# Four unread TensorE products at the end of each of twenty steps of the first attention

## The chip, the core and the metric

The kernel runs on one core of one Trainium2 chip. The metric is device time in microseconds (us). A core has a tensor engine (TensorE, PE in the rows), a vector engine (VectorE, DVE), a scalar engine (ScalarE, ACT), GpSimd (POOL) and a queue that issues DMA transfers (SP). Each works through its own instructions in order and waits on semaphores.

## The reference

Two transformer blocks, each an attention and a layer of experts, over 8 sequences of 256 tokens with 128 features, all float32. Cut to what matters here:

```python
x = x + attention0(layernorm(x))      # 16 heads of 8, low-rank q and kv, RoPE, causal softmax
x = x + experts0(layernorm(x))        # softmax gate, best 2 of 8, GELU, a shared product, layernorm
x = x + attention1(layernorm(x))      # chunked linear attention with retrieval
x = x + experts1(layernorm(x))        # gate with bias, best 2 of 8, ReLU
```

```python
scores = jnp.einsum('bqhd,bkhd->bhqk', q, k) * scale
scores = jnp.where(causal, -jnp.inf, scores)
out = jnp.einsum('bhqk,bkhd->bqhd', softmax(scores), v)
probs = softmax(flat @ gate_W); topk_w, topk_idx = top_k(probs, 2)
```

## The kernel before

The program has four stages in a row: the first attention (to about 236 us in the profiled execution), the first experts, the second attention, the second experts. All loops are unrolled, and the order on each engine is written out by hand.

**The first attention** runs as a pipeline of 60 steps: `STEPS0` counts c from -2 to 12 and s from 0 to 3, and the text below numbers them u = 4c + s, from -8 to 51. A batch (one sequence) has four head groups, so head group p = 4b + g belongs to batch b = p // 4. In step u TensorE does, in this order: the score products for the row maxima of batch c (as long as c is below 8), the scores of head group u-5 (`prob_scores0`, lines 1568 and 1570), the weighing of head group u-6 (`weigh0`, lines 1594 and 1597), and then work that comes once in four steps: turning the attended rows (`turn_o`, line 1642), turning them back (`turn_back`, line 1651), the output product (`give_out0`, line 1659). Between scores and weighing lie ACT's exponentials (line 1282, three per head group) and POOL's causal mask (line 622). Step 31 is the last with maxima. From 32 on only the tail of the pipeline is left: scores until step 36, weighing until step 37, and the rest.

**Routing** for the experts is done within the same steps (`route_rows`), in four groups of batches: 0 to 2, 3 and 4, 5 and 6, and 7 (routing groups 0 to 3). For each: VectorE adds the attention to X (`residual0`, line 889) and norms the rows (line 921), TensorE transposes them (line 1488), ACT copies (line 1305), TensorE does the gate products (line 1502), VectorE stores them (line 935) and chooses two experts a token in some 12 small operations, the last of which writes `picked` (line 957). TensorE ranks the choices (lines 1514 to 1525), VectorE turns that into slots (`sloti`, line 974), and POOL scatters each tile of 128 rows to a buffer in HBM with two indirect DMAs (line 689). Groups 2 and 3 have 4 and 2 tiles, so 8 and 4 scatters. Group 2 is transposed in step 38, goes through the gates in step 39 and is ranked in step 42; group 3 in steps 42, 43 and 46. In a step, transposes come first, then gates, then ranks.

**The experts** wait until all rows have been scattered, then gather tiles of 128 rows (SP), transpose them (line 1698) and multiply (lines 1706 and 1715).

**The ring of banks.** PSUM has eight banks. Seven are a ring: `ring0()` lists every use in the order in which TensorE comes to it, and the n-th use takes bank n modulo 7. `take` lets TensorE wait until the use seven places earlier has been read:

```python
at = AT0[kind, b, k] - NRING
if at >= 0:
    if RING0[at][0] in ROUTING:
        pe.wait_ge(*routing_read(0, *RING0[at]))
    else:
        wait(pe, *read_of(*RING0[at]))
return bank0(kind, b, k)
```

Of the kernel before, what the change touches and what calls it, by code (L numbers as in the profile page):

```python
# [16 lines left out]
P = 128  # L17
B, S, D = 8, 256, 128
# [126 lines left out]
def build(nc, inp, out, last_stage=3):  # L145
    ctx = ExitStack()
    with ctx:
        def sb(name, shape, dt=F32):
            return ctx.enter_context(nc.sbuf_tensor(name, shape, dt))
# [23 lines left out]
        identb = sb("identb", [P, P], BF16)  # L173
        aboveb = sb("aboveb", [P, P], BF16)
# [173 lines left out]
        def wait(eng, name, b, k):  # L348

            sm, c, before = tables[-1][name]  # L350
            value = b * c + k
            if isinstance(value, int) and value <= 0:
                return
            eng.wait_ge(sm, value + before + 1)

        def signal(ins, name):
            ins.then_inc(tables[-1][name][0], 1)
# [11 lines left out]
        def inside(b):  # L369
            return 0 <= b < B  # L370
# [3 lines left out]
        def group(l, u):  # L374

            return FROM[l].get(u, -1)
# [8 lines left out]
        def routing_banks(l, u):  # L385

            q = group(l, u - 1)
            if q >= 0:
                yield from (("rT", q, n) for n in range(rT_banks(q)))
            q = group(l, u - 2)  # L390
            if q >= 0:
                yield from (("gate", q, n) for n in range(gate_banks(l, q)))
            q = group(l, u - 5)
            if q >= 0:
                yield ("rank", q, 0)
                if q == len(GROUPS) - 1:
                    yield ("count", q, 0)
# [4 lines left out]
        def rT_banks(q):  # L402
            return (size(q) + 3) // 4

        def gate_banks(l, q):
            return size(q) // 2 if l == 0 else 1

        def routing_read(l, kind, q, k):

            m = ms[l]  # L410
            if kind == "rT":
                return m["rT_copied"], sum(rT_banks(a) for a in range(q)) + k + 1 + 1
            if kind == "gate":
                return m["logits"], (2 if l == 0 else 1) * (sum(gate_banks(l, a) for a in range(q)) + k + 1) + 1
            if kind == "rank":
                return m["slotted"], 2 * q + 1 + 1
            return m["placed"], 1 + 1
# [3 lines left out]
        def ring0():  # L421

            for c, s in STEPS0:
                u = 4 * c + s
                for kind, n in (("max", 0), ("max", 1), ("max", 2), ("prob", 0), ("prob", 1), ("prob", 2)):
                    b, g = (c, s) if kind == "max" else divmod(u - 5, 4)
                    if inside(b):
                        yield (kind, b, 3 * g + n)
                if s == 0 and inside(c - 1):
                    yield from (("mTr", c - 1, n) for n in range(2))  # L430
                if s == 0 and inside(c - 3):
                    yield ("outp", c - 3, 0)
                if s == 1 and inside(c + 1):
                    yield from (("sel", c + 1, n) for n in range(3))
                if s == 1 and inside(c + 2):
                    yield ("xT", c + 2, 0)
                if s == 2 and inside(c - 2):
                    yield ("tok", c - 2, 0)
                if s == 2 and inside(c + 2):
                    yield from (("proj", c + 2, n) for n in range(3))  # L440
                if s == 3 and inside(c - 2):
                    yield ("onT", c - 2, 0)
                yield from routing_banks(0, u)

        RING0 = list(ring0())
        AT0 = {e: n for n, e in enumerate(RING0)}
# [3 lines left out]
        def read_of(kind, b, k):  # L450

            if kind == "sel":
                return ("keyed", b, 1) if k == 0 else ("stacked", b, k)
            if kind == "proj":
                return ("turned", b, k + 1) if k < 2 else ("v_copied", b, 1)
            return READ0[kind][0], b, k + 1

        def bank0(kind, b, k=0):
            return ps[:, AT0[kind, b, k] % NRING, :]
# [1000 lines left out]
        def _(pe):  # L1460
# [8 lines left out]
            def take(kind, b, k=0):  # L1469

                assert next(taken) == (kind, b, k)
                at = AT0[kind, b, k] - NRING
                if at >= 0:
                    if RING0[at][0] in ROUTING:
                        pe.wait_ge(*routing_read(0, *RING0[at]))
                    else:
                        wait(pe, *read_of(*RING0[at]))
                return bank0(kind, b, k)
# [49 lines left out]
            def route_rows(l, u, take):  # L1528

                if group(l, u - 1) >= 0:  # L1530
                    turn_rows(l, group(l, u - 1), take)
                if group(l, u - 2) >= 0:
                    gate_rows(l, group(l, u - 2), take)
                if group(l, u - 5) >= 0:
                    rank_rows(l, group(l, u - 5), take)
# [118 lines left out]
            def give_out0(b):  # L1654

                wait(pe, "onT_copied", b, 1)
                bank = take("outp", b)
                for t in range(2):
                    mm = pe.matmul(bank[:, t * P:(t + 1) * P], onT0[:, t * P:(t + 1) * P], wout[:], start=True, stop=True)
                signal(mm, "outp")  # L1660

            pe.wait_ge(w_copied, 2)
            pe.wait_ge(consts_cast, 5)
            for c, s in STEPS0:
                u = 4 * c + s
                for part in range(4):
                    if inside(c):
                        max_scores(c, s, part)
                    if 0 <= u - 5 < 4 * B and part < 3:
                        prob_scores0(u - 5, part)  # L1670
                if inside(c):
                    masks0(c, s)
                if s == 0 and inside(c - 1):
                    turn_max(c - 1)
                if 0 <= u - 6 < 4 * B:
                    weigh0(u - 6)
                if s == 0 and inside(c - 3):
                    give_out0(c - 3)
                if s == 1 and inside(c + 1):
                    spread0(c + 1)  # L1680
                if s == 1 and inside(c + 2):
                    turn_x0(c + 2)
                if s == 2 and inside(c - 2):
                    turn_o(c - 2)
                if s == 2 and inside(c + 2):
                    project0(c + 2)
                if s == 3 and inside(c - 2):
                    turn_back(c - 2)
                route_rows(0, u, take)
            assert next(taken, None) is None  # L1690

            def experts(l):
# [252 lines left out]
```

## Time and profile before

| | |
|---|---|
| runs | 697.03, 702.74, 701.58 us, median 701.58 |
| profiled execution | 701.46 us, span of its instructions 699.6 us |
| TensorE busy | 503.1 us of the span, 4454 matmul records |
| VectorE, ScalarE, GpSimd busy | 381.2, 273.1, 296.2 us |
| mean granted TensorE clock | 0.84 of full speed |

Times in the rows count from the span's start. A row of the timeline gives start, duration, engine, line, operation, output and inputs, how many are merged (x3), and in brackets how long the engine had been idle before and what released it. A float32 product appears as two records, so four transposes can read x4 to x8. The end of a matmul is modelled, and neighbours overlap. The granted clock is a share of 2.4 GHz: 1.00 is 2.4 GHz, 0.50 is 1.2 GHz.

### The profile page before, as it was taken

How to read it: one execution, taken by the hardware profiler on the slowest of the kernel's cores; microseconds unless marked ns; L12 is line 12 of the kernel's file. 1: busy time of each engine (PE TensorE's matmuls, PEld its weight loads, DVE VectorE, ACT ScalarE, POOL GpSimd, SP SyncE). 2: the span in 40 equal slices, each digit the busy share in tenths (PEclk: the TensorE clock that was granted, in tenths of full speed). 3: DMA queues.
4: the chain of work that ended last, by engine and by line, in shares of the span. 5: the costliest groups of instructions: out<-in, count | busy, mean ns of one | idle time of the engine just before them, and what ended most of it. 6: DMA issues, size and time to landing. Idle time of an engine off the chain costs nothing.

```text
span 699.6 us, 14032 instructions
## 1 busy us (share of the span) xinstructions
PE 503.1 (72%) x4454; PEld 404.1 (58%) x4454; DVE 381.2 (54%) x1179; ACT 273.1 (39%) x745; POOL 296.2 (42%) x399
## 2 busy tenths in 40 slices
PE   1598988887795149999104858899787941699990
PEld 0465655554453149999104746666565631599990
DVE  3367677876765613333497325465767665133333
ACT  0114455433352136676001324555454310466660
POOL 2223554432756574444100143454447555144441
PEclk9998799997887569999655759899999765799996
DMA  6995000000000112222699000000000001122216
GB/s 208 319 318 212 2 1 1 1 1 2 28 22 31 34 45 64 70 68 59 233 323 363 12 0 1 1 3 2 1 1 28 22 32 39 44 70 64 70 56 191
DMA packets 28440, 53.20 MB, mean 76 GB/s; under 512 B 4865, under 2 KB 24273, under 8 KB 27313
## 3 DMA queue, kind: packets, MB, share of 16 engines
q1 hardware_dynamic: 23824, 42.85, 19.0%
q0 software_dynamic: 4544, 9.45, 3.9%
q8 instruction: 39, 0.64, 0.4%
q14 instruction: 33, 0.26, 0.1%
HBM read 41.79 MB, written 29.81 MB: 102 GB/s over the span
## 4 chain that ended last, share of the span: by engine, by line
PE 54%; DVE 25%; issue 7%; POOL 6%; DMA 4%; ACT 2%; SPq 2%; POOLq 0%; DVEq 0%; ACTq 0%
PE ps L1715 11%; PE ps L1706 10%; DVE negm L855 4%; POOL xbuf L689 2%; PE ps L1817 2%; PE ps L1558 2%; PE ps L1628 2%; PE ps L1802 2%; DMA YB<-ybuf 1%; DVE rsc L921 1%; PE ps L1629 1%; PE ps L1778 1%; PE ps L1698 1%; PE ps L1828 1%; PE ps L1594 1%
## 5 line engine op out<-in xcount | busy, mean ns | idle before, releaser
L725 POOL DMA_INDIRECT ybuf<-yt,xg x78 | 75.2, 965 | 93.0 <-DVE yt L1043 81.8
L1351 ACT ACTIVATE probs<-ps,o 128x128 f32<-128x128 f32 x312 | 88.9, 368 | 48.8 <-PE ps L1706 48.8
L1706 PE MATMUL ps<-xgT,o 128*128 128x128 f32 x624 | 85.2, 281 | 2.0 <-issue 2.0
L1715 PE MATMUL ps<-w,probs 128*128 x624 | 86.2, 282 | 0.0
L855 DVE TENSOR_REDUCE negm<-ps 128x2 f32<-128x512 f32 (+1 forms) x96 | 60.3, 684 | 37.2 <-PE ps L1545 29.3
L1706 PEld LDWEIGHTS ps<-xgT,o 128*128 128x128 f32 x624 | 78.6, 198 | 2.6 <-issue 2.1
L689 POOL DMA_INDIRECT xbuf<-rsc,sloti x64 | 62.3, 973 | 36.4 <-DVE sloti L974 20.6
L1715 PEld LDWEIGHTS ps<-w,probs 128*128 128x128 f32 x624 | 75.8, 192 | 0.9
L622 POOL TENSOR_SCALAR_AFFINE_SELECT probs<-probs 128x512 f32<-128x512 f32 x64 | 39.3, 638 | 71.2 <-ACT probs L1282 70.7
L1037 DVE COPY o<-w 128x516 f32 x78 | 34.6, 444 | 63.5 <-issue 34.8
L1282 ACT ACTIVATE probs<-ps 128x512 f32<-128x512 f32 x96 | 51.3, 603 | 43.6 <-PE ps L1568 42.1
L766 POOL TENSOR_SCALAR_AFFINE_SELECT probs<-probs 128x512 f32<-128x512 f32 x64 | 39.3, 641 | 55.5 <-ACT probs L1414 55.2
L1043 DVE COPY yt<-ps 128x128 f32<-128x128 f32 x78 | 22.7, 291 | 66.4 <-PE ps L1715 47.9
L1698 PE MATMUL ps<-misc,xg 128*128 128x128 f32 x78 | 22.4, 287 | 34.0 <-DMA xg<-xbuf 34.0
L1414 ACT ACTIVATE probs<-ps 128x512 f32<-128x512 f32 x64 | 34.8, 599 | 16.7 <-PE ps L1778 16.7
L1181 DVE SCALAR_TENSOR_TENSOR X<-ps,GT,X 128x128 f32<-128x128 f32 x80 | 27.9, 349 | 17.4 <-PE ps L1817 15.4
L1736 PE MATMUL ps<-misc,YB 128*128 128x128 f32 x16 | 4.4, 381 | 41.6 <-DVE YB L1104 41.6
L1343 ACT ACTIVATE xgT<-ps 128x128 f32<-128x128 f32 x78 | 21.7, 278 | 31.9 <-PE ps L1698 31.9
L1802 PE MATMUL ps<-probs,vst 128*32 128x128 f32 x512 | 24.2, 292 | 11.1 <-POOL probs L766 10.7
L1698 PEld LDWEIGHTS ps<-misc,xg 128*128 128x128 f32 x78 | 11.5, 147 | 34.7 <-issue 32.9
L738 POOL MEMSET vst<- 128x1536 f32 x3 | 4.1, 1377 | 61.3 <-DVE mv L1086 32.8
L1736 PEld LDWEIGHTS ps<-misc,YB 128*128 128x128 f32 x16 | 2.9, 231 | 41.9 <-issue 41.7
(269 smaller groups left out, 1143.9 us busy)
## 6 DMA issues: line engine op xcount, KB each, us to landing
xbuf<-in_c_pads SPq DMA_DIRECT2D x16, 1122.0 KB, 18.5
xg<-xbuf SPq DMA_DIRECT2D x78, 66.0 KB
w<-in_w SPq DMA_DIRECT2D x2, 2064.0 KB
w<-in_w SPq DMA_DIRECT2D x2, 2048.0 KB
YB<-ybuf SPq DMA_DIRECT2D x8, 512.0 KB, 5.6
ybuf<-yt,xg POOLq DMA_INDIRECT x78
X<-in_x SPq DMA_DIRECT2D x4, 256.0 KB, 3.6
probs<-in_c_sel SPq DMA_DIRECT2D x2, 512.0 KB, 6.6
```

What stands on the lines that cost most here:

```text
L622: last = pool.affine_select(out=diag, in_=diag, compare_op=ALU.is_ge, fill=0.0, base=0, pattern=[[0, 4], [1, P]], channel_multiplier=-1)
L689: pool.indirect_dma_start(out=xbuf[l][:, :], out_offset=bass.IndirectOffsetOnAxis(ap=sloti[:, k, t:t + 1], axis=0), in_=rsc[:, t % SLOTS, ...
L725: pool.indirect_dma_start(out=ybuf[l][:, :], out_offset=bass.IndirectOffsetOnAxis(ap=xg[n % AHEAD][:, D:D + 1].bitcast(I32), axis=0), in_= ...
L766: signal(pool.affine_select(out=chunk, in_=chunk, compare_op=ALU.is_ge, fill=0.0, base=0, pattern=[[0, 4], [1, P]], channel_multiplier=-1) ...
L855: signal(dve.tensor_reduce(dst, src, AX.X, ALU.max, negate=True), "maxed")
L1282: signal(act.activation(probs[p % 2][:, 512 * n:512 * (n + 1)], bank0("prob", p // 4, 3 * (p % 4) + n), ACT.Exp, scale=QK_SCALE), "probs_d ...
L1351: ins = act.activation(hidT[n % 3][:, c * P:(c + 1) * P], ps[:, q, c * P:(c + 1) * P], ACT.Gelu if l == 0 else ACT.Relu, bias=w1s[q][:, FF ...
L1414: signal(act.activation(probs[u % 2][:, n * 4 * P:(n + 1) * 4 * P], bank1("prob", u // 4, 2 * (u % 4) + n), ACT.Copy), "probs_done")
L1698: pe.transpose(ps[:, 4 + n % 2, 0:P], xg[n % AHEAD][:, 0:D], ident).then_inc(m["x_turned"], 1)
L1706: mm = pe.matmul(ps[:, n % 2, c * P:(c + 1) * P], w1s[n % 2][:, c * P:(c + 1) * P], xgT[n % 2][:], start=True, stop=True)
L1715: mm = pe.matmul(ps[:, 6 + n % 2, 0:D], hidT[n % 3][:, c * P:(c + 1) * P], w2[:, ds(e * FF + c * D, D)], start=False, stop=(c == FC - 1))
L1802: mm = pe.matmul(ps[32 * j:32 * j + 32, BO, cols], flat[:, at:at + 32], probs[u % 2][:, (4 * n + j) * P:(4 * n + j + 1) * P], start=(t == ...
```

## The change

A new use of the ring, `filler`, is listed at the end of each step with c at least 8, which are steps 32 to 51, twenty in all. In each, TensorE takes a bank and runs four products of the bf16 identity with the bf16 causal mask, broadcast to 512 columns, each with `start=True`. They signal nothing, and nobody reads the bank. The use seven places after a filler waits for no reader.

```diff
@@ ring0
                 yield from routing_banks(0, u)
+                if c >= B:
+                    yield ("filler", c, s)
@@ take
-                if at >= 0:
+                if at >= 0 and RING0[at][0] != "filler":
@@ tensor
+            def filler(c, s):
+
+                bank = take("filler", c, s)
+                for _ in range(4):
+                    pe.matmul(bank, identb[:], aboveb[:].unsqueeze(1).broadcast_to((P, 4, P)), start=True, stop=True)
@@ the loop over STEPS0
                 route_rows(0, u, take)
+                if c >= B:
+                    filler(c, s)
```

The other engines' instructions stand as before. On TensorE, steps 32 to 34 (`prob` and `weigh` of head groups 27 to 29; `keys_1` and `qst` are those of batch 7, `vst_2` and `vst_3` the values of batches 6 and 7) read before:

```order
L1659 MATMUL ps<-wout,onT 128x128 x2
L1568 MATMUL ps<-qst,keys_1 128x512 x2
L1570 MATMUL ps<-qst,keys_1 128x512
L1594 MATMUL ps<-probs,vst_2 32x256 x4
L1597 MATMUL ps<-probs,vst_2 32x128 x4
L1568 MATMUL ps<-qst,keys_1 128x512 x2
L1570 MATMUL ps<-qst,keys_1 128x512
```

And now, with all lines two to ten lower in the file and the filler at line 1668:

```order
L1661 MATMUL ps<-wout,onT 128x128 x2
L1668 MATMUL ps<-aboveb,identb 128x512 x4
L1570 MATMUL ps<-qst,keys_1 128x512 x2
L1572 MATMUL ps<-qst,keys_1 128x512
L1596 MATMUL ps<-probs,vst_2 32x256 x4
L1599 MATMUL ps<-probs,vst_2 32x128 x4
L1668 MATMUL ps<-aboveb,identb 128x512 x4
L1570 MATMUL ps<-qst,keys_1 128x512 x2
L1572 MATMUL ps<-qst,keys_1 128x512
```

A filler stands between one step's weighing and the next step's scores. Further down, steps 38 to 43 (turned rows of routing groups 2 and 3, `rsc`; gates; rank of group 2) read before:

```order
L1488 MATMUL ps<-misc,rsc 128x128 x4
L1651 MATMUL ps<-misc,on 128x128 x2
L1502 MATMUL ps<-gates,rowsT 128x136 x4
L1659 MATMUL ps<-wout,onT 128x128 x2
L1488 MATMUL ps<-misc,rsc 128x128 x2
L1514 MATMUL ps<-regionb,identb 128x32
```

And now, from the same transposes to the rank of group 3, which begins with `L1516`:

```order
L1490 MATMUL ps<-misc,rsc 128x128 x4
L1668 MATMUL ps<-aboveb,identb 128x512 x4
L1653 MATMUL ps<-misc,on 128x128 x2
L1504 MATMUL ps<-gates,rowsT 128x136 x4
L1668 MATMUL ps<-aboveb,identb 128x512 x4
L1661 MATMUL ps<-wout,onT 128x128 x2
L1668 MATMUL ps<-aboveb,identb 128x512 x8
L1490 MATMUL ps<-misc,rsc 128x128 x2
...
L1668 MATMUL ps<-aboveb,identb 128x512 x4
L1504 MATMUL ps<-gates,rowsT 128x136 x2
L1668 MATMUL ps<-aboveb,identb 128x512 x12
L1516 MATMUL ps<-regionb,identb 128x16
```

One filler stands between the transposes and the gates of group 2, two ahead of the transposes of group 3, one between the rank of group 2 and the gates of group 3, and three between these and the rank of group 3. Behind that rank the last six follow (24 products), ahead of the experts' first transpose.

## Rows read from the trace of the kernel before

**Rows 1.** The page's first line.
```profile
span 699.6 us, 14032 instructions
```
**Rows 2.** Windows: stretch, its length, busy us of each engine (count), granted clock, DMA.
```profile
206.00:207.00 1.00, 0.49 (x12) 0.32 (x16) 0.96 (x3) 1.00 (x4) 0.45 (x1) 1.00 0.01 0
213.00:214.00 1.00, 0.16 (x2) 0.00 (x0) 0.24 (x1) 0.00 (x0) 0.96 (x1) 1.00 0.20 68
214.00:215.00 1.00, 0.00 (x0) 0.00 (x0) 0.93 (x7) 0.00 (x0) 0.99 (x3) 1.00 0.20 68
215.00:216.00 1.00, 0.71 (x13) 0.50 (x16) 0.83 (x7) 0.00 (x0) 0.83 (x2) 0.85 0.00 0
225.00:230.00 5.00, 0.00 (x0) 0.00 (x0) 4.32 (x24) 0.00 (x0) 0.00 (x0) 0.59 0.00 0
```
**Rows 3.** Timeline of 203 to 216 us, ACT, POOL, VectorE and TensorE.
```profile
203.24 1.57 ACT L1282 ACTIVATE probs<-ps 128x512 f32<-128x512 f32 x3 [1.78 <-PE ps L1568]
204.26 0.95 POOL L689 DMA_INDIRECT xbuf<-rsc,sloti  x1 [0.30 <-issue]
204.96 1.54 DVE L957 TENSOR_TENSOR picked<-first 128x32 bf16<-128x32 f32 x1
205.23 1.23 POOL L622 TENSOR_SCALAR_AFFINE_SELECT probs<-probs 128x512 f32<-128x512 f32 x2
206.51 0.64 PE L1594 MATMUL ps<-probs,vst 128*32 128x256 f32 x8 [1.15 <-POOL probs L622]
208.68 1.58 ACT L1282 ACTIVATE probs<-ps 128x512 f32<-128x512 f32 x3 [1.07 <-PE ps L1568]
211.66 0.64 PE L1594 MATMUL ps<-probs,vst 128*32 128x256 f32 x8 [0.51 <-POOL probs L622]
215.29 0.74 PE L1594 MATMUL ps<-probs,vst 128*32 128x256 f32 x8 [2.14 <-POOL probs L622]
```
**Rows 4.** Chain of waits, 198 to 256 us: start, us, engine, output, line.
```profile
213.76 0.42 DVE X L889
219.06 1.11 PE ps L1488 x4
220.92 1.98 PE ps L1502 x8
226.03 0.42 DVE X L889
```
**Rows 5.** Timeline of 230 to 262 us, POOL, VectorE and TensorE.
```profile
233.12 0.96 POOL L689 DMA_INDIRECT xbuf<-rsc,sloti  x1 [9.70 <-DVE sloti L974]
237.85 0.17 DVE L974 CAST sloti<-slot 128x4 int32<-128x4 f32 x1
243.29 0.96 POOL L689 DMA_INDIRECT xbuf<-rsc,sloti  x1 [0.30 <-issue]
252.43 0.45 PE L1698 MATMUL ps<-misc,xg 128*128 128x128 f32 x1 [16.05 <-DMA xg<-xbuf]
253.75 1.92 PE L1706 MATMUL ps<-xgT,o 128*128 128x128 f32 x8
260.39 1.06 PE L1706 MATMUL ps<-xgT,o 128*128 128x128 f32 x8
```
**Rows 6.** Timeline: products of line 1543 at half clock, then at the full.
```profile
38.62 1.46 PE L1543 MATMUL ps<-aboveb,identb 128*128 128x512 bf16 x3
41.05 0.61 PE L1543 MATMUL ps<-aboveb,identb 128*128 128x512 bf16 x1
154.81 0.82 PE L1543 MATMUL ps<-aboveb,identb 128*128 128x512 bf16 x3
159.47 0.39 PE L1543 MATMUL ps<-aboveb,identb 128*128 128x512 bf16 x1
```
**Rows 7.** Timeline of TensorE: four transposes at either clock, and routing group 3.
```profile
207.29 0.66 PE L1642 MATMUL ps<-misc,o 128*128 128x128 f32 x4
217.19 1.12 PE L1642 MATMUL ps<-misc,o 128*128 128x128 f32 x4 [0.72 <-issue]
230.44 0.69 PE L1488 MATMUL ps<-misc,rsc 128*128 128x128 f32 x2 [7.12 <-DVE rsc L921]
236.12 0.19 PE L1521 MATMUL ps<-picked,onesb 128*128 128x8 bf16 x1 [2.42 <-DVE picked L957]
```

## The prediction

> **What bounds the kernel now.** The profiled execution took 701.46 us around a span of 699.6 us [rows 1]. The median of the runs shown is 701.58 us, 0.1 us away, so a change worked out against the one holds for the other. The change touches only steps 32 to 51. I read first the windows of this stretch, for who is busy and which clock TensorE was granted [rows 2]; then the timeline, for which engine waits for which [rows 3]; then the chain of waits, for where TensorE lies on the path [rows 4].
>
> Until about 215 us TensorE runs at 2.4 GHz [rows 2], and three engines hand head groups on: scores (TensorE), exponentials (ACT), mask (POOL), weighing (TensorE) [rows 3]. From 213 us the path is a ladder [rows 4]: the output product of batch 6, a VectorE run from its residual at 213.76 to normed rows at 219.0, the transposes of routing group 2 (line 1488), an ACT copy, the gate products (line 1502, to 222.90), a second VectorE run to 230.4, the transposes of group 3 and, behind them, the rank of group 2. These give the slots, and POOL then sends 12 scatters back to back from 233.12, one every 1.27 us (eight of them to 243.29), until about 248 [rows 5]. The slots of group 3 are written at 237.85 to 238.02, but their first scatter starts at 243.29, when its turn has come: 5.3 us of slack. So the start of the scatters decides, not TensorE's last rank at 236 us, which the printed chain goes through. The gathered rows release TensorE at 252.43 after 16.05 us of idling [rows 5]. From there a shift of the first scatter is a shift of the end.
>
> **The price of a filler.** It is the very instruction of the causal mask, line 1543: identb and aboveb, 128x512, bf16. Three of these spanned 0.82 us and one 0.39 at the full clock, so each further one takes (0.82-0.39)/2 = 0.215 us; at half clock (1.46-0.61)/2 = 0.425 us [rows 6]. Four occupy TensorE for 0.86 us at 2.4 GHz and 1.70 us at 1.2 GHz. All eighty would be 17 or 34 us if each lay on the path. The Trainium skill ("TensorE: Matmul & The Clock Gate", Back-to-back issue gap) gives about 131 ns for a 512-column product in a sustained stream with its weight loads; by that a filler of four costs an estimated 0.52 us, and the sum below would come out near -0.5 us, 701.0. Here the trace disagrees, with 215 ns for this instruction, and decides.
>
> **Steps 32 to 35, partly on the path.** Call the fillers F0 to F19. F0 stands ahead of scores 28: exponentials 28 slip by 0.86 us, from 203.24 to 204.10, and end near 205.7. POOL was held by a scatter (204.26, 0.95 us) until 205.2 anyway, so mask 28 moves from 205.23 to about 205.8 [rows 3]: **+0.6**, the rest is hidden. F1 falls into TensorE's 1.15 us wait for that mask: 0. F2 stands ahead of scores 30, for which ACT had been idle 1.07 us when they came at 208.68: **+0.86** goes through. F3 stands ahead of scores 31 and so of weighing 30, where TensorE had waited 0.51 us for the mask [rows 3]; with F2, scores, weighing 29 and F3 in one line TensorE is now the later of the two, by some **0.25**. Weighing 30 and the output product of batch 6 come 1.7 us later, and VectorE's 5.2 us run from 213.76 passes that on.
>
> **Steps 36 and 37, hidden.** F4 stands in the 2.14 us before weighing 31 [rows 3]; F5 between weighing 31 and four transposes that had 0.72 us of idling ahead [rows 7]. At the full clock both cost 0, within 0.1.
>
> **Steps 38 and 39, where clock comes back.** Before, the clock fell inside 215 to 216 us, after TensorE had been busy 0.16 us in one microsecond and not at all in the next; at 206 to 207 it stayed up with 0.49 [rows 2]. Now F4 lies in that gap (about 214.7 to 215.6), F5 and F6 in the following ones, and the longest that is left is some 1.75 us. I take it that the clock stays. The four transposes at 219.06 then take 0.6 us in place of 1.11 (four of this shape took 0.66 at 2.4 GHz and 1.12 at 1.2 [rows 7]) and the gates 1.1 in place of 1.98, by the expert products, 1.06 against 1.92 [rows 5]. Written out: normed rows 219.06+1.7 = 220.75; transposes to 221.35; F6 to 222.2, beside ACT's copy; turning back, two transposes, to 222.5; gates to 223.6. They had ended at 222.90: **+0.7 us** is left. The clock returns 1.5 us, and F6 takes some 0.5 of it.
>
> **Steps 39 to 51, hidden.** F7 ahead of the output product of batch 7: VectorE takes its residual only at 226.03 [rows 4], behind its choosing. F8 and F9 lie in the 7.12 us before 230.44 [rows 7]. The transposes of group 3 and the rank of group 2 have no filler just ahead: 0, or -0.3 with a full clock (0 taken, since 4 us of idling remain ahead). F10 delays the gates of group 3 and F11 to F13 its rank: at half clock 1.70 and 5.10 us, less 2.4 us of idling ahead of that rank at 236.12 [rows 7], so 4 to 5 us. This eats POOL's slack of 5.3 us and no more; cost 0, and with the clock rising half as much is eaten. F14 to F19 (5.2 us full, 10.2 half) run inside the 16.05 us of idling [rows 5]: 0, ending by 243 to 248.
>
> **Bank waits.** A filler takes one of seven banks, so later takers look back over fewer readers. The one that tightens: the second scores 29 now wait for the residual of batch 5, which VectorE does after `picked`. That took 1.54 us from 204.96, across POOL's scatter and mask 28, and ended with the mask [rows 3]. With mask 28 later, POOL pauses between the two and it may end at once: 0 taken. If it ends with the mask again, the scores wait until about 207.4 and weighing 30 is 0.8 us later: bound +0.8.
>
> Sum: 0.6 + 0.86 + 0.25 - 1.0 = +0.7 us; 701.46 + 0.7 = **702.2 us**. Ends: -1.5 (D) and +4.0 (B with the bank wait).
>
> **Rivals.** *A, the sum above*: 702.2, chance 0.62. *B, slower: the clock falls all the same.* For it: it fell after two nearly idle microseconds, and 219.0 to 220.75 stays idle; against: every other gap is halved. Then nothing comes back and F6 at 1.70 us stands between transposes and gates: 220.75 + 1.11 + 1.70 + 0.56 + 1.98 = 226.1 in place of 222.90, +3.2, **704.7**; it decides if the granted clock of 219 to 224 us is 0.5. Chance 0.2. *C, a faster start of the experts: the clock outlasts the tail.* For it: the first expert group took 1.92 us against 1.06 later, the second must lie between, so 0.9 to 1.7 us can be had. Against: the fillers are done 5 to 9 us before 252.4, and 225 to 230 us without TensorE brought the clock down [rows 2]. 702.2 - 1.3 = **700.9**. Chance 0.07. *D, the fillers cost less on the path than one mask product after another*: with nothing paid and the clock kept, 701.46 - 1.5 = **700.0**. Chance 0.07. The price in the Trainium skill, above, would be a case between D and A. *E, something outside this stretch*, such as a clock that falls elsewhere because all is shifted: 0.04, either way. That the products aren't run gets nothing: all eighty stand in the new order.
>
> **The numbers.** The runs before lie 4.4 us below to 1.3 above the profiled execution, so a median can land off its own profile by some of that. A to D and the greater part of this spread give 698 to 706. About 1% (7 us) is what a measurement of this kernel can tell from no change. No case reaches it: B with the bank wait, and group 3 late on POOL besides, makes 5 or 6. Faster 0.03, within 1% 0.91, slower 0.06.
>
> **What would show it.** In the new profile: four fillers 0.86 us apart from what follows; exponentials 30 about 1.4 us later than 208.68; the clock at 1.0 from 216 to 224 us; gates of group 2 in 1.1 us; the first of the 12 scatters near 233.8, still 1.27 us apart; the experts' first transposes near 253.1 at half clock. It is wrong if the scatters of group 3 wait for their slots, if the first scatter moves by over 2 us, or if the time moves while that scatter doesn't.

## The result, and the profile after

The changed kernel took 707.74 us at the median of ten runs, the kernel before 698.38 us in ten runs of the same session: a ratio of **1.0112 (95% interval 1.0069 to 1.0155)**, which is some 7.8 us. Two disturbed runs of the changed kernel are in its median but not in the ratio. The forecast was 702.2 us, between 698 and 706, and no difference that can be told. The profiled execution took 708.08 us, 6.6 more than the one before. Its page begins, for [rows 1]:

```profile
span 706.3 us, 14187 instructions
```

Behind the new method's two added lines all numbers are 2 higher; behind the filler (its products are line 1668) 10 higher. The windows, as in [rows 2] (stretch, length, busy us of PE, PEld, DVE, ACT, POOL, granted clock, DMA), first a stretch that ends where F0 comes, then two behind it:

```profile
198.00:205.00 7.00, 7.00 (x35) 4.16 (x34) 4.31 (x19) 1.58 (x3) 3.16 (x4) 0.50 0.09 30
216.00:224.00 8.00, 5.71 (x44) 3.20 (x45) 5.44 (x25) 1.32 (x3) 6.59 (x11) 1.00 0.14 48
225.00:230.00 5.00, 2.95 (x16) 1.39 (x14) 2.90 (x14) 0.38 (x1) 1.30 (x4) 1.00 0.10 30
```

From 216 to 230 us the clock is up, as forecast; the kernel before had 0.59 from 216 to 224 and again from 225 to 230. But the half clock that ended at 198.6 us before lasted here until 205.1, so F0 took 1.85 us, and exponentials 28 came 2.55 us later in the trace, 4.06 counted from exponentials 27. For [rows 3], the timeline:

```profile
203.48 1.85 PE L1668 MATMUL ps<-aboveb,identb 128*128 128x512 bf16 x4
205.79 1.57 ACT L1284 ACTIVATE probs<-ps 128x512 f32<-128x512 f32 x3 [5.83 <-PE ps L1570]
211.86 1.58 ACT L1284 ACTIVATE probs<-ps 128x512 f32<-128x512 f32 x3 [1.84 <-PE ps L1570]
```

The chain of waits, for [rows 4]:

```profile
216.96 0.42 DVE X L891
222.25 0.66 PE ps L1490 x4
223.98 1.80 PE ps L1504 x8
225.81 0.42 DVE SH L937
226.31 0.92 another core or an unknown queue
227.25 0.42 DVE SH L937
230.37 0.42 DVE X L891
241.51 7.24 another core or an unknown queue
248.77 0.20 DVE ranks L969
255.01 10.18 DVE o L1039
265.32 2.05 PE ps L1716 x8
```

The transposes of group 2 take 0.66 us and its gates, in TensorE's own records, 1.09, as forecast; the chain gives the gates 1.80, up to their first reader, and VectorE reads the second gate bank only at 227.25, 2.3 us behind the gates' recorded end (224.91); in the kernel before it was 0.04 us. Twice the chain goes through something that it can't name. The longer place, and the end of the stage, in the timeline (for [rows 5]):

```profile
237.45 0.97 POOL L691 DMA_INDIRECT xbuf<-rsc,sloti  x1 [10.84 <-DVE sloti L976]
241.34 0.17 DVE L959 TENSOR_TENSOR picked<-first 128x16 bf16<-128x16 f32 x1
242.12 0.17 PE L1524 MATMUL ps<-picked,beforeb 128*128 128x16 bf16 x1
242.19 4.70 PE L1668 MATMUL ps<-aboveb,identb 128*128 128x512 bf16 x20
248.77 0.19 DVE L969 TENSOR_TENSOR ranks<-first,ps 128x32 f32<-128x32 f32 x1 [7.26 <-remote]
250.25 0.96 POOL L691 DMA_INDIRECT xbuf<-rsc,sloti  x1 [2.98 <-DVE sloti L976]
255.01 10.17 DVE L1039 COPY o<-w 128x516 f32 x1 [1.07 <-issue]
255.02 4.50 POOL L720 TENSOR_TENSOR X<-X,rows 128x2048 f32<-128x2048 f32 x1
259.49 5.40 POOL L723 TENSOR_SCALAR SH<-SH 128x2048 f32<-128x2048 f32 x1
259.56 0.45 PE L1708 MATMUL ps<-misc,xg 128*128 128x128 f32 x1 [9.10 <-DMA xg<-xbuf]
265.32 2.05 PE L1716 MATMUL ps<-xgT,o 128*128 128x128 f32 x8 [4.36 <-DVE o L1039]
```

The last rank product is recorded until 242.28, but VectorE, idle for 7.26 us, reads the ranks at 248.77. So POOL's ninth scatter waits 2.98 us for its slots (0.30 us is usual between scatters), which the forecast named as the sign of its failure. The chain of small VectorE operations behind the ranks then ends in the first expert weights, copied by line 1039. Before, these copies and POOL's wide additions did not meet:

```profile
243.93 0.55 DVE L1037 COPY o<-w 128x516 f32 x1 [1.05 <-issue]
244.69 0.43 DVE L1037 COPY o<-w 128x516 f32 x1 [0.21 <-issue]
248.05 4.51 POOL L718 TENSOR_TENSOR X<-X,rows 128x2048 f32<-128x2048 f32 x1
```

Now they start together, and a copy of 0.43 to 0.55 us takes 10.17, until POOL's two operations end at 264.9. The first expert product slips from 253.75 to 265.32, by 11.6 us. Of this 4 come back in the look-up stage, whose clock happened to rise earlier: from its first transposes to the first scores of layer 2 it took 42.1 us in place of 46.2.

### The profile page after: what moved, and what is told of

It is laid out like the page before. It is cut to its first block, busy times and chain, and to the rows that moved or that the text cites. A ratio compares the mean times of both kernels' runs of the same rounds, so it can differ in the third digit from the quotient of the medians.

```text
span 706.3 us, 14187 instructions
## 1 busy us (share of the span) xinstructions
PE 518.5 (73%) x4534; PEld 406.8 (58%) x4534; DVE 388.3 (55%) x1179; ACT 272.7 (39%) x745; POOL 296.8 (42%) x399
## 4 chain that ended last, share of the span: by engine, by line
PE 55%; DVE 26%; issue 7%; POOL 4%; DMA 3%; SPq 2%; ACT 1%; another core or an unknown queue 1%; DVEq 0%; POOLq 0%; ACTq 0%
PE ps L1725 10%; PE ps L1716 10%; DVE negm L857 4%; PE ps L1827 2%; PE ps L1560 2%; PE ps L1570 2%; PE ps L1812 2%; DMA YB<-ybuf 2%; PE ps L1630 2%; PE ps L1596 1%; DVE o L1039 1%; DVE rsc L923 1%; PE ps L1631 1%; PE ps L1788 1%; PE ps L1708 1%
## 5 line engine op out<-in xcount | busy, mean ns | idle before, releaser
L1039 DVE COPY o<-w 128x516 f32 x78 | 43.3, 557 | 55.8 <-issue 34.6
L1708 PEld LDWEIGHTS ps<-misc,xg 128*128 128x128 f32 x78 | 11.6, 149 | 28.4 <-issue 26.7
```

The lines of the kernel that those rows point to most:

```text
L1039: dve.tensor_copy(w1s[n % 2], w1[:, ds(e * W1, W1)]).then_inc(m["staged"], 1)
L1708: pe.transpose(ps[:, 4 + n % 2, 0:P], xg[n % AHEAD][:, 0:D], ident).then_inc(m["x_turned"], 1)
```

## Experiments

Places are compared from the start of exponentials 27, the last work ahead of F0, in us. "Rank" is the read of the last ranks, counted from the first of the 12 scatters; "copies" is the first expert product, counted from the first expert transposes.

| kernel | residual 6 | first scatter | rank | copies | ratio to before, 95% |
|---|---|---|---|---|---|
| before | 13.87 | 33.23 | 4.23 | 1.32 | 1 |
| changed | 18.58 | 39.07 | 11.32 | 5.76 | 1.0112 (1.0069 to 1.0155) |
| F0 to F13 | 18.85 | 39.30 | 11.35 | 5.93 | 1.0163 (1.0104 to 1.0222) |
| F14 to F19 | 15.27 | 34.83 | 4.24 | 1.35 | 1.0009 (0.9972 to 1.0046) |
| F0 to F9 | 15.42 | 36.38 | 4.33 | 1.37 | 1.0058 (1.0008 to 1.0109) |
| F4 to F9 | 13.95 | 34.44 | 4.34 | 1.25 | 0.9991 (0.9946 to 1.0035) |
| F10 to F13 | 13.95 | 33.49 | 11.44 | 5.91 | 1.0176 (1.0096 to 1.0255) |
| no filler, products in the look-up only: 28 | 13.91 | 34.38 | 5.74 | 1.22 | see below |
| the same, 48 | 13.89 | 33.24 | 4.26 | 1.28 | see below |

The clock makes some of the spread: in a run with no filler ahead of step 42, residual 6 came at 20.5, since the clock was at half from 183 to 217 us. Runs are therefore compared where it was up, or within the rank and copies columns. The last two rows are the look-up kernels from further down; until 360 us they run the program of the kernel before. So the kernel before shows by itself two outcomes: a first scatter at 33.2 or 34.4, and a rank at 4.23 to 4.26 or 5.74. A difference of that size between two single traces tells nothing.

**Which fillers make the rank late.** Fillers in steps 32 to 45 only:

```
-                if c >= B:
+                if B <= c and u < 46:
```

> Fillers F0 to F13 only; the six behind the last rank (F14 to F19) are left out. Theory 1 (TensorE's signals are held while more products stream behind them): the rank product of group 3 is read by VectorE within 1.3 us of its recorded end, not 6.5; scatters of group 3 follow those of group 2 without a wait; VectorE's two weight copies are done before POOL's wide additions; the first of the 12 scatters stays at about 237.5 us, the first expert product comes near 258.0 and the ratio to the kernel before is 1.005 to 1.007. Theory 2 (the fillers ahead, F10 to F13, put TensorE behind its records): the ranks are read 4 us or more after the recorded product all the same, the copies meet the additions, and the ratio stays at 1.010 to 1.012. Theory 3 (the scatters' own transfers hold the signals, whatever TensorE does): as theory 2.

Measured: 1.0163, and the rank as late as with all fillers. The timeline, VectorE and POOL:

```profile
237.04 0.18 DVE L959 TENSOR_TENSOR picked<-first 128x16 bf16<-128x16 f32 x1
244.51 0.19 DVE L969 TENSOR_TENSOR ranks<-first,ps 128x32 f32<-128x32 f32 x1 [7.29 <-remote]
245.99 0.96 POOL L691 DMA_INDIRECT xbuf<-rsc,sloti  x1 [3.03 <-DVE sloti L976]
```

Nothing stands behind the rank on TensorE, and it is read 7.5 us after picked all the same. My first theory, that products streaming *behind* the rank hold its signal, falls. Its counterpart, with `if u >= 46:`:

> Fillers F14 to F19 only; steps 32 to 45 are as in the kernel before. Theory 1: the first of the 12 scatters at 233.1 us as before; the rank product of group 3 recorded near 236.2 is read by VectorE only 4 to 6.5 us later, at 240 to 243 in place of 237.35; since POOL's turn comes at 243.3 the scatters lose nothing, but the chain of small VectorE operations behind the ranks, 6.2 us, puts the two weight copies at 246.5 to 249, beside POOL's wide additions (248.05 to 258): the first expert product comes at 253.8 if they get through, near 258 if not; ratio 1.000 to 1.006. Theory 2: ranks within 1 us of the product, everything as before, ratio 1.000 within 0.002.

Measured: 1.0009, the rank on time:

```profile
232.27 0.17 DVE L959 TENSOR_TENSOR picked<-first 128x16 bf16<-128x16 f32 x1
233.74 0.19 DVE L969 TENSOR_TENSOR ranks<-first,ps 128x32 f32<-128x32 f32 x1 [1.29 <-PE ps L1524]
```

All fillers, but F14 behind a wait for the slots of group 3:

```
+                if u == 46:
+                    pe.wait_ge(ms[0]["slotted"], 2 * 3 + 2 + 1)
                 if c >= B:
                     filler(c, s)
```

> All fillers, but TensorE waits for the slots of group 3 before F14, so that nothing stands behind the last rank and count. Theory 1: ranks within 1.3 us of the product (near 243.3), scatters of group 3 in their turn from about 247.6, weight copies done near 250, before POOL's additions start; first expert product near 258; ratio 1.005 to 1.007. Theory 2 and theory 3: ranks late by 4 us or more, as with all fillers; ratio 1.010 to 1.012. A rival of theory 1, that streaming anything beside the scatters slows these: the scatters of group 3, beside F14 to F18, come more than 1.27 us apart.

Measured: 1.0115 (1.0047 to 1.0184), rank at 11.39. The scatters of group 3 beside F14 to F18 stayed 1.26 us apart. This agrees: what matters is ahead of the rank. F0 to F9, and F10 to F13, alone (`u < 42`; `42 <= u < 46`):

> Fillers F0 to F9 only. By the runs so far F11 to F13 alone make the last rank late: from picked to ranks 1.5 us as before in place of 7.4, scatters of group 3 in their turn, weight copies done before POOL's wide additions. The first of the 12 scatters stays 2.5 to 4.6 us later than before (counted from the eighth exponentials), and with it the first expert product: ratio 1.002 to 1.006. If the ranks are late here too, F0 to F9 do it, and the ratio is 1.010.

> Fillers F10 to F13 only. By the runs so far these alone make the rank late: first of the 12 scatters as before; ranks of group 3 some 11.3 us behind that scatter in place of 4.2, scatters of group 3 wait about 3 us, weight copies run into POOL's additions and take about 10 us: first expert product 6 to 8 us later, ratio 1.004 to 1.010. If it takes F0 to F9 as well, the ratio is 1.000 to 1.003.

Measured: 1.0058 with the rank on time, and 1.0176 with the rank at 11.44 and the copies at 5.9 us. F10 to F13 make the rank late by themselves. That their ratio lies above the whole change's is no finding: the intervals overlap, and the six runs lie between 697.04 and 713.06 us.

**Late work or late signals.** A signal on the last product of each filler and on three early products of the last rank (tiles 3, 7 and 11; the expectation counts a fourth, which the edit does not mark), read by nobody:

```
+                mm.then_inc(marks, 1)                 # filler: behind its fourth product
+                        if l == 0 and t % 4 == 3:     # rank_rows: behind the count product
+                            mm.then_inc(marks, 1)
```

> The changed kernel, with a signal on the last product of each filler and on four of the early count products (tiles 3, 7, 11, 13) of the last rank, that nobody waits for: it tells when TensorE is really done with each. Theory R (the records are right, only the signals of rank and count are held back): the marks of F11 to F13 come 0.86 us apart at the full clock, 1.70 at half, near their recorded ends. Theory S (TensorE works slower than its records say while POOL's scatters send rows): marks of F11 to F13 about 1.9 us apart and four marks of the rank 0.5 to 1 us apart, the last near the read of the ranks; fillers away from scatters 0.86 apart. Theory B (products one behind another into the same bank are slower than products into different banks, anywhere): every filler takes about 1.9 us from the end of what stands ahead, with or without scatters.

In a second kernel POOL also holds its eight scatters of group 2 until group 3 has its slots:

```
-                pool.wait_ge(m["slotted"], 2 * q + 2 + 1)
+                pool.wait_ge(m["slotted"], 2 * (3 if l == 0 and q == 2 else q) + 2 + 1)
```

> As the run with the marks, and POOL holds back the eight scatters of group 2 until the slots of group 3 are written, so that no scatter runs beside F10 to F13 and the last rank. Theory S: from the choice of group 3 (picked) to its ranks the time falls from 7.4 us to 2 or less, and the marks of F11 to F13 come 0.86 us (full clock) or 1.70 us (half) apart. Theory B: 7.4 us stays, and marks 1.9 us apart. Theory R: as S or B, by what holds the signals back; the marks follow the records.

Measured, in the semaphore events of the two traces (us; a few marks are missing from the records):

```
marks, scatters from 241.32:   F10 241.46 | then 244.53, 246.96, 249.14, 252.00
  rank 252.75, count 252.80, F14 to F18: 252.86 252.91 252.97 253.03 253.09
  recorded ends: F11 243.65, F12 244.52, F13 245.38, rank 246.15, F14 247.07 ... F18 251.67
marks, scatters held:          F11 234.02, F12 235.26, F13 236.12, tiles 3, 7, 11: 236.33 236.53 236.73
  recorded ends: F11 234.00, F12 235.24, F13 236.11, tiles 236.31 236.51 236.72
```

Without scatters every mark comes 0.01 to 0.02 us after the recorded end, and the timeline has the rank 1.75 us after picked:

```profile
235.16 0.17 DVE L960 TENSOR_TENSOR picked<-first 128x16 bf16<-128x16 f32 x1
236.70 0.17 PE L1527 MATMUL ps<-picked,beforeb 128*128 128x16 bf16 x1
236.91 0.19 DVE L970 TENSOR_TENSOR ranks<-first,ps 128x32 f32<-128x32 f32 x1 [1.57 <-PE ps L1527]
```

Beside scatters the signals fall behind by up to 6.6 us and are let go together, 0.5 us after the eighth scatter's rows had landed (252.29). Of the six marks between F10 and the rank four are recorded, 2.2 to 2.9 us apart, which is even slower than theory S expected, but the five of F14 to F18 arrive within 0.23 us; the work between the first and the last of them, sixteen products, takes 3.4 us at the full clock. So the work was done and its signals were held, and the forecast was wrong in taking a recorded end for a signal. My theory S, slower work beside scatters, falls with that for these products; its condition, the scatters, stands. In the Trainium skill ("Perfetto Trace Analysis", Tensor Engine Instruction) the end that the profiler gives for a product is estimated, and the signal goes out only later, once PSUM has acknowledged the writes; the trace agrees, with a gap of 0.02 us at most places and of 6.6 us here. No run here tells what stands in the way.

**Columns or instructions.** F10 to F13 alone, with one 512-column product each; with four of 64; with sixteen of 32:

```
-                for _ in range(4):                            # one product
+                for _ in range(1):
-                    pe.matmul(bank, identb[:], aboveb[:].unsqueeze(1).broadcast_to((P, 4, P)), ...)
+                    pe.matmul(bank[:, 0:64], identb[:], aboveb[:, 0:64], ...)       # four of 64
+                for n in range(16):                           # sixteen of 32
+                    pe.matmul(bank[:, 32 * n:32 * n + 32], identb[:], aboveb[:, 0:32], ...)
```

> Fillers F10 to F13 only, each of one product of 512 columns. In proportion to the columns (7.1 us for sixteen products) the ranks come 1.8 us later: 6.0 us behind the first scatter, slots before POOL's turn comes, no wait of the scatters; the weight copies 1.8 us later, near the start of POOL's additions but ahead of them: ratio 1.000 to 1.002. If it is a threshold, they stay at 4.2 us (under it) or jump to 11.4 us (over it), then with the ratio of full F10 to F13.

> Fillers F10 to F13 only, each of four products of 64 columns in place of 512: the same number of instructions, an eighth of the columns. If the number of instructions holds the signals: ranks of group 3 about 11.4 us behind the first of the 12 scatters, scatters of group 3 wait 3 us, ratio as with full F10 to F13 (1.005 to 1.015). If TensorE's time or columns do: ranks 4.3 to 5.2 us behind that scatter, no wait, weight copies before POOL's additions; ratio 1.000 to 1.002.

> Fillers F10 to F13 only, each of four products of 64 columns, once more, since the first run had the low clock from 217 us on: ranks 8.6 us behind the first of the 12 scatters again if the instructions count; below 6 us if the low clock made them late.

> Fillers F10 to F13 only, each of sixteen products of 32 columns: as many columns as one 512-column product a filler, but 64 instructions in place of 4. If the columns set how late the rank is: ranks 5.7 us behind the first of the 12 scatters, as with one wide product a filler. If the number of instructions does: 11 us or more behind it, held until the eight scatters of group 2 have landed.

| F10 to F13 | products | columns in all | rank |
|---|---|---|---|
| none (before; and the look-up kernels) | 0 | 0 | 4.23; 5.74, 4.26 |
| one of 512 | 4 | 2048 | 5.74 |
| four of 64 (two runs) | 16 | 1024 | 8.63, 8.64 |
| four of 512 | 16 | 8192 | 11.44 |
| sixteen of 32 | 64 | 2048 | 11.74 |

```profile
229.73 1.49 PE L1668 MATMUL ps<-aboveb,identb 128*128 128x32 bf16 x48
232.79 0.17 DVE L959 TENSOR_TENSOR picked<-first 128x16 bf16<-128x16 f32 x1
232.83 0.17 PE L1518 MATMUL ps<-picked,onesb 128*128 128x16 bf16 x1 [0.51 <-issue]
234.30 0.17 PE L1520 MATMUL ps<-picked,onesb 128*128 128x8 bf16 x1 [1.23 <-issue]
235.73 0.17 PE L1520 MATMUL ps<-picked,onesb 128*128 128x8 bf16 x1 [1.19 <-issue]
237.17 0.17 PE L1520 MATMUL ps<-picked,onesb 128*128 128x8 bf16 x1 [1.19 <-issue]
241.46 0.19 PE L1524 MATMUL ps<-picked,beforeb 128*128 128x16 bf16 x1 [0.48 <-issue]
241.74 0.19 DVE L969 TENSOR_TENSOR ranks<-first,ps 128x32 f32<-128x32 f32 x1 [8.78 <-PE ps L1524]
```

These are the sixteens: 48 products that occupy TensorE for 1.49 us, over 1.5 us before picked, and the ranks are read 9 us after it. Here it isn't the rank's signal that is held, for that comes 0.07 us behind the recorded end. TensorE's products themselves start late: from 232.8 to 238.6 us those of the last rank start three or four at a time, some 1.4 us apart, where the kernel before has one every 0.03 us. So in this run work beside scatters is slow in the records as well, at a pace of some 0.36 us a product, as theory S had it. With the 16 wide products of F10 to F13 alone the records show no such stop ahead of the rank, and its signal comes 6.14 us late instead.

With the same columns in 4 products the rank comes 6 us earlier, so instructions count, not columns alone. What 4 products cost isn't shown: 5.74 is also what a run without any has. 16 products of 64 columns bring 8.63, 2.9 to 4.4 us more than none, which is 0.18 to 0.28 us each. The granted clock was 0.5 at the rank of the first and third rows alike, so the clock doesn't make that difference. Columns add (16 products with 1024 against 8192: 2.8 us); and near 11.5 us it ends, when the eight scatters have landed. With four of 64 the scatters did not wait for their slots, but VectorE met POOL's additions all the same, one operation earlier: a multiplication of 128x16 just ahead of the copies took 8.50 us (0.17 in the kernel before), and the first expert product came 5.98 and 5.84 us behind the transposes. The ratios (0.9994, 0.9938 to 1.0051, with four of 64; 1.0056, 1.0001 to 1.0111, with one of 512; the sixteens not timed) tell nothing here. The kernel before, with marks on seven early products of its own last rank:

> The kernel before, without fillers, with a signal on seven of the early count products of the last rank (tiles 1, 3, ... 13), that nobody waits for. The records put four products between two marks, 0.1 us apart. If these signals too are held beside scatters, they come 0.3 to 0.8 us apart, the last of them near 237, just before the read of the ranks; if the 1.0 us of the rank's signal is a fixed delay, all seven come 0.1 us apart near their records.

Measured: the first scatter starts at 235.06. The first three marks come within 0.02 us of the records, at 235.01, 235.11 and 235.22; the other four, recorded until 235.31, 235.42, 235.53 and 235.63, come at 235.67, 237.14, 237.92 and 239.38, and the rank at 5.78. So signals within the rank's own 33 small products are held too. That the seven marks made the rank later than 4.23 isn't shown, for without any mark it came at 5.74 once:

```profile
236.92 0.17 DVE L957 TENSOR_TENSOR picked<-first 128x16 bf16<-128x16 f32 x1
239.89 0.19 DVE L967 TENSOR_TENSOR ranks<-first,ps 128x32 f32<-128x32 f32 x1 [2.79 <-remote]
```

This is the run with 28 products in the look-up, at that time still the program before; its last rank product is recorded until 237.38. The 1.0 us between the recorded rank and its read in the kernel before (2.5 us here) was the visible end of the hold.

**F4 to F9: the clock that was to come back** (`36 <= u < 42`):

> Fillers F4 to F9 only, all of them between the scores of the last heads and the transposes of group 3. Theory 1 (signals of TensorE are held while POOL's scatters run and TensorE has much to do beside them): the residual of batch 6 comes as before, the one of batch 7 and the first of the 12 scatters 1.3 to 1.9 us later than before, though the granted clock may be 1.0 at the gates; the rank is on time; ratio 1.000 to 1.004. Theory 2 (the sum on record: clock won back): both come about 1 us earlier than before, ratio 0.997 to 1.000.

Measured: residual 6 as before (13.95), the clock at 1.00 from 210 to 222 us, and the first scatter not earlier but 1.2 us *later*. The transposes that turn batch 7 back, recorded until 216.50, are signalled at 218.29, the second gate bank, recorded until 218.73, at 219.77: POOL's scatters of group 1 run until 218.81. The time (0.9991) can't tell. Nor do the fillers alone make such a wait: in the run just shown, without any, the second gate bank is recorded until 222.77 and signalled at 223.93. From residual 6 to the first scatter it is 20.4 to 21.0 us in all eight traces with F4 to F9 and unchanged scatters; of the ten without them eight have 19.3 to 19.8 and two 20.4 and 20.5.

**The collision.** POOL's two wide operations cut to 8 elements a row:

> All fillers; POOL's two wide operations ahead of its expert loop (X + beta, SH * 0.5) work on 8 elements a row in place of 2048, so part of the layer's residual and shared branch is left out. Theory 1: the ranks are as late as with all fillers (read some 6.5 us after the product), but VectorE's two weight copies take about 0.5 us each in place of 10.5 for both; the first expert product follows the transposes, near 261 in place of 265.3; ratio about 1.005, 4.4 us below the changed kernel. If the copies are long for another reason (the weights' address, memory), they stay near 10 us and the ratio stays at 1.011.

Measured: ranks as late (11.36), 1.0000 (0.9964 to 1.0036), and

```profile
248.16 0.43 DVE L1039 COPY o<-w 128x516 f32 x1 [1.07 <-issue]
252.47 0.45 PE L1708 MATMUL ps<-misc,xg 128*128 128x128 f32 x1 [9.25 <-DMA xg<-xbuf]
253.85 1.92 PE L1716 MATMUL ps<-xgT,o 128*128 128x128 f32 x8
```

Its ratio also gains from the work left out. With all work kept, but POOL waiting for the copies:

```
                     pool.wait_ge(m["normed"], NT + 1)
+                    pool.wait_ge(m["staged"], 2 + 1)
```

> All fillers; POOL waits for VectorE's first two weight copies before its wide additions. If the additions hold VectorE's copies: copies of about 0.5 us each, first expert product 1.3 us behind the first transposes in place of 5.8; POOL's additions, now later, hold the third copy instead and take back up to 3 us: ratio 1.004 to 1.009, below the changed kernel's 1.011. If something else makes the copies long, they stay at 10 us and POOL waits as well: ratio 1.015 or more.

Measured: 1.0045 (1.0003 to 1.0087), copies at 1.34:

```profile
252.47 0.43 DVE L1040 COPY o<-w 128x516 f32 x1 [1.08 <-issue]
253.80 4.50 POOL L721 TENSOR_TENSOR X<-X,rows 128x2048 f32<-128x2048 f32 x1 [1.35 <-issue]
258.11 1.91 PE L1717 MATMUL ps<-xgT,o 128*128 128x128 f32 x8
```

The meeting of the two engines cost 4.4 us at the first expert product. The time it cost in the end is not shown by this repair: POOL's additions, now later, met the third and fourth copies (2.93 us for the two), and from the first scatter to the look-up's first transposes it is 149.6 us, as with the change (149.8) and not as in the kernel before (143.0). The ratios don't part the two either, 1.0045 and 1.0112, for their intervals overlap. In the Trainium skill ("SBUF — State Buffer", SBUF: two separate sides) VectorE and GpSimd lock a shared pair of ports against each other for whole instructions; the trace agrees, with 10.17 against 0.43 us for the same copy. By the records the copy started 0.01 us ahead (255.01 against 255.02) and waited all the same, through both of POOL's operations.

**The same products where no scatter runs.** In the kernel before, 28 of them ahead of the look-up stage and 16 behind its scores:

```
+            def warm(bank, n):
+                for _ in range(n):
+                    pe.matmul(ps[:, bank, :], identb[:], aboveb[:].unsqueeze(1).broadcast_to((P, 4, P)), start=True, stop=True)
             def look_up():
                 pe.wait_ge(look_loaded, 64)
+                pe.wait_ge(ms[0]["mixed"], 96)
+                warm(3, 28)
...
                 mm.then_inc(ls["scores"], 1)
+                warm(2, 16)
```

> The kernel before with no filler beside scatters, but 28 products of the same kind (128x512, bf16) just ahead of the look-up stage, started when VectorE's first normalising pass of that stage is done (near 362 us, TensorE idle until 376), and 16 behind its scores (near 400, idle until 407). No scatter of POOL runs there. If a clock kept up by idle products is worth time where no signal is held: granted clock 1.0 over most of 376 to 392 us (before: half until 386) and of 407 to 420, first layer-2 attention scores 4 to 6 us earlier counted from the look-up's first transposes, ratio 0.991 to 0.996. If the products delay the look-up (clock stays low, 28 products take 11.9 us) it starts at 376 all the same and the ratio is 1.000 to 1.003. If signals are held behind products without scatters too, the look-up's first copies come late by some us: ratio over 1.003.

Measured: 1.0009 (0.9971 to 1.0048). The products cost nothing and no signal of the stage was held, but they ended 5.48 us before its transposes and the clock was 0.50 from 376 to 386 us. From the look-up's first transposes to the first scores of layer 2 it took 44.1 us, 46.2 in the kernel before; this tells nothing, since the traces without these products have 42.0 to 46.4, by when the clock rose in each. With `warm(3, 48)`:

> As the run before it, with 48 products in place of 28 ahead of the look-up: these ended 5.5 us before its first transposes, and the granted clock fell as the look-up began. 20 more, 0.215 us each, end about 1.2 us before it. If the clock then stays at 1.0 over 376 to 386 us, each of the first three pairs of tiles takes 1.5 us in place of 2.9 and the first layer-2 scores come 5 to 6.5 us earlier than in the kernel before, counted from the look-up's first transposes: ratio 0.990 to 0.997. If the clock falls in that stretch all the same: 2 us as in the run before, ratio 0.997 to 1.001.

Measured: **0.9885 (0.9838 to 0.9932)**, 692.44 us against 699.80 for the kernel before in the same session, so faster; those 46.2 us are 39.5, below all other traces. Windows as above, the kernel before first, then this one:

```profile
376.00:386.00 10.00, 9.87 (x40) 8.80 (x41) 5.23 (x18) 2.54 (x7) 0.00 (x0) 0.50 0.91 384
```
```profile
376.00:386.00 10.00, 9.84 (x75) 9.05 (x76) 7.74 (x25) 4.06 (x12) 0.00 (x0) 1.00 0.93 392
```

75 products in place of 40 in the same ten microseconds. The DMA engines were 0.93 busy there, with transfers that SP issues, and of 40 signals of TensorE from 360 to 420 us none came over 0.34 us behind its product's recorded end.

## Why the prediction was wrong, point by point

- **Steps 32 to 35, +1.7 us: right.** Where F0 met a full clock, residual 6 came 1.5 us later (15.42 against 13.87; 15.35 to 15.45 in four more runs), exponentials 30 likewise 1.5. That the changed kernel's own profile shows more is the clock at F0, which a run without fillers shows too.
- **Steps 38 and 39, clock comes back, -1.0 us: wrong in sign.** The clock came back and the products were as quick as forecast. But the signals of turning back and gates were held beside the scatters of group 1: from residual 6 to the first scatter 20.96 us in place of 19.36 (F0 to F9), +1.6. Some 1.1 of this also came up in two of ten traces without these fillers, so the +1.6 is no exact price; in none of eight did the first scatter come earlier.
- **F10 to F13 "eats POOL's slack of 5.3 us and no more; cost 0": this is the step that failed.** It was worked out by TensorE's time alone, 6.8 us at half clock less 2.4 of idling, and took the end of the rank product for the moment at which VectorE can read it. Behind the first scatter the rank's product is recorded 1.6 us later than before (4.83 against 3.22 us), well inside the slack; but its signal comes 6.46 us behind that record in place of 0.99. Together the ranks are read 7.1 us later, so the scatters of group 3 wait some 2.7 us more. The slack was read rightly; the wait for the signal was put at nothing.
- **What the late slots trigger was not followed.** Behind them on VectorE stands the chain to the first weight copies, which ended 2.9 us before POOL's additions (the three rows of before, above). With the rank the copies come some 7 us later behind the first scatter, the additions only 2.6, so they meet: 4.4 us more. The prediction let POOL lose its slack and stopped there.
- **F14 to F19, 0: right** (1.0009 alone).
- **Bank wait, rivals.** The bank wait did not show. None of the rivals was it: B's condition, a low clock at 219 to 224 us, did not hold (1.00). The nearest was the falsifier, scatters of group 3 waiting for slots.

Together at a full clock: 3.2 by the first scatter (36.38 against 33.23), 2.6 to 3.0 for group 3's scatters, 4.4 for the copies, some 10 us at the first expert product. The timed difference is 7.8 us; what comes back later, in the look-up, goes with the clock's phase in each run, and I can't give its share.

**Open:** what in the scatters holds TensorE's signals, POOL's writing of their descriptors or the rows' transfer; no run takes these two apart. Open too is why an instruction costs 0.2 to 0.4 us there, why the signals are late with 16 products and the products themselves with 64, and why the kernel before has two outcomes.

## What to carry to other kernels

TensorE's idle time was free to fill here where no scatter of POOL ran beside it, or where nobody waited for a signal of it soon after; it was not where both held. Look for scatters issued by POOL in the same stretch, and compare each recorded product's end with the start of the engine that reads it. When a step eats slack, follow what stands behind its reader until the next meeting of two engines, not only to the step that had the slack. Products that keep the clock up paid once here, 1.2%: the stage behind them was bound by TensorE, they reached up to it, and no scatter ran beside them.

## What the runs showed of the hardware that was not expected

- Signals of TensorE come 0.01 to 0.04 us after the recorded end of the product at most places, but up to 7 us after it while POOL sends rows by indirect scatters (41 GB/s from 233 to 238 us in the kernel before; the transfers of 392 GB/s beside the look-up held nothing).
- How late goes first by the number of TensorE's instructions: with 64 products of 32 columns the rank is read 11.7 us behind the first scatter, with 4 of 512 columns, as many in all, 5.7, which a run without any has too (4.2 or 5.7).
- With 64 products ahead, TensorE's own products start three or four at a time, some 1.4 us apart, while the scatters run; without fillers they start every 0.03 us.
- A VectorE copy of 0.43 us took 10.17 beside two POOL operations of 4.50 and 5.40 us.
